# The state-space phase rewritten: in place in PSUM, unrolled slots, the D term on TensorE

## The edit

The start-up and the MLP phase stay, apart from a constant that is made at the start. In the state-space phase:

- All 16 chunks are unrolled into "slots"; every engine has one list per slot, and the next block's projection, convolution and turns are spread over the slots of the block before.
- The D term is left out of the scores. Three passes of x with a constant diagonal (skip_hi, skip_lo) add it into the bank of y.
- C is not scaled by exp(cs) any more. TensorE multiplies the state with the plain C into the bank of y, and VectorE scales that bank in place; GpSimd's product and its "lo" half go away.
- Decay, scores and gated y are worked on in place in PSUM. The "lo" half of the scores moves from GpSimd to VectorE.
- The convolution has its last tap and the bias made by ScalarE in the bank, and VectorE adds three taps there, the last of them writing to SBUF. The next projection into that bank waits for these taps, not for ScalarE's copy.
- The normalisation of x and the residual's scaling move from VectorE to ScalarE. The copy of x and B ahead of the turn goes away.

```diff
 TensorE
-                for n, (l, r) in enumerate(split_passes(xb_hi, xb_lo, att_hi, att_lo)):
-                    nc.tensor.matmul(p_y[:, :], l[:, q % 2, 0, :], flat(r[:, q % 2, :, :]), start=(n == 0), stop=False,
...
-                    for n, (l, r) in enumerate(split_passes(s_hi, s_lo, cp_hi, cp_lo)):
...
+            def project(j, g):
+                kind, col, _ = IN_GROUPS[g]
...
+                elif 3 <= g < 3 + CONV:
+                    t.wait_ge(s["tap"].sem, s["tap"].at(j, (TAPS - 1) * (g - 2)))
+                elif g >= 3 + CONV:
+                    t.wait_ge(s["in_out"].sem, s["in_out"].at(j, g - 1))
...
+            def from_state(i, q):
+                t.wait_ge(s["s_hi_made"].sem, s["s_hi_made"].at(i, q + 1))
+                t.wait_ge(s["s_lo_made"].sem, s["s_lo_made"].at(i, q + 1))
+                t.wait_ge(s["y_lo_made"].sem, s["y_lo_made"].at(i, q))
+                for h in range(HEADS):
+                    for n, (l, r) in enumerate(split_passes(s_hi, s_lo, c_hi, c_lo)):
+                        ins = nc.tensor.matmul(p_y[:, h * P:(h + 1) * P], l[:, q % 2, h, :], r[:, h, :],
+                                               start=(h == 0 and n == 0), stop=False, skip_group_check=True)
+                ins.then_inc(s["yo_ps"].sem, 1)
...
+            def straight(i, q):
+                t.wait_ge(s["xb_hi_made"].sem, s["xb_hi_made"].at(i, q + 1))
+                t.wait_ge(s["xb_lo_made"].sem, s["xb_lo_made"].at(i, q + 1))
+                t.wait_ge(s["yo_scaled"].sem, s["yo_scaled"].at(i, q + 1))
+                for l, r in split_passes(xb_hi, xb_lo, skip_hi, skip_lo):
+                    nc.tensor.matmul(p_y[:, :], l[:, q % 2, 0, :], flat(r[:, :, :]), start=False, stop=False,
...
+            def slot(i, q):
+                j, more = i + 1, i + 1 < BLOCKS
+                if q == 0:
+                    turn(j, 0)
+                cumulate(i, q)
+                turn_xb(i, q)
+                scores(i, q)
+                if q == 0:
+                    turn(j, 1)
+                from_state(i, q)
+                between(i, q)
+                if q == 0:
+                    turn(j, 2)
+                    turn(j, 3)
+                elif more:
+                    project(j, 3 * q - 1)
+                if (i, q) != FIRST:
+                    output(*prior(i, q))
                 if more:
+                    project(j, 3 * q)
+                if more and q == TILES - 1:
+                    project(j, 3 * q + 1)
+                straight(i, q)
+                new_state(i, q)
+                within(i, q)
+                if more and q == 0:
+                    turn_dt(j)
+                if more and q < TILES - 1:
+                    project(j, 3 * q + 1)
 ScalarE
+                    nc.scalar.copy(raw[:, n, :, TAPS - 1:], bank(g)[:, :].rearrange("p (b t) -> p b t", b=BATCH))
+                    nc.scalar.activation(bank(g)[:, :], bank(g)[:, :], ACT.Identity, bias=cb_sb[:, n:n + 1],
+                                         scale=cw_sb[:, n, TAPS - 1:TAPS]).then_inc(s["in_out"].sem, 1)
...
+                    nc.scalar.activation(xin[:, u, :], xin[:, u, :], ACT.Identity, bias=lz[:, 1, u:u + 1],
...
+                nc.scalar.activation(xr[:, u, :], xr[:, u, :], ACT.Identity, bias=keep[:, TILES + u:TILES + u + 1],
...
 GpSimd
-                nc.gpsimd.tensor_tensor(cp32[:, :, :], c_of(i, u), ecs[:, :, :], ALU.mult).then_inc(s["cp_made"].sem, 1)
...
-                nc.gpsimd.tensor_tensor(flat(cp_lo[:, q % 2, :, :]), flat(cp32[:, :, :]),
...
-                nc.gpsimd.tensor_tensor(flat(att_lo[:, q % 2, :, :]), flat(att32[:, :, :]),
...
 VectorE
+                out = sums if k < TAPS - 2 else cxs(j, n * BT, BT).rearrange("p (b t) -> p b t", b=BATCH)
+                nc.vector.scalar_tensor_tensor(out=out, in0=raw[:, n, :, k:k + CW], scalar=cw_sb[:, n, k:k + 1],
+                                               in1=sums, op0=ALU.mult, op1=ALU.add).then_inc(s["tap"].sem, 1)
...
+                nc.vector.tensor_tensor(p_y[:, :], p_y[:, :], flat(ecs[:, q % 2, :, :]), ALU.mult)\
+                    .then_inc(s["yo_scaled"].sem, 1)
...
+                nc.vector.tensor_tensor(p_s[:, :], p_s[:, :], flat(mix[:, :, :]), ALU.mult).then_inc(s["scored"].sem, 1)
...
-                for h in range(HEADS):
-                    ins = nc.vector.scalar_tensor_tensor(out=att32[:, h, :], in0=ident[:, :], scalar=head_sb[:, 1, h:h + 1],
-                                                         in1=att32[:, h, :], op0=ALU.mult, op1=ALU.add)
-                ins.then_inc(s["att_made"].sem, 1)
...
+            def slot(i, q):
+                j, more = i + 1, i + 1 < BLOCKS
+                c = more and 0 < q < TILES - 1
+                if q == 0:
+                    turn(j, 0)
+                    turn(j, 1)
+                if c:
+                    tap(j, 3 * q - 2, 0)
+                    tap(j, 3 * q - 2, 1)
+                scale_from_state(i, q)
+                if c:
+                    tap(j, 3 * q - 2, 2)
+                mix_decay(i, q)
+                weigh_x(i, q)
+                if q == 0:
+                    turn(j, 2)
+                score(i, q)
...
+                low_xb(i, q)
+                if (i, q) != FINAL:
+                    low_state(*following(i, q))
+                low_att(i, q)
...
+                update_state(i, q)
...
+                gate_y(i, q)
...
+                low_y(i, q)
...
```

More of the change, by code:

```diff
@@ L211, in cxs, with bank, xb_of @@
+        def bank(g):
+            return p_in[(g + 1) % 2]
         def cxs(i, first, count):
-            return cx[:, bass.ds((i % 2) * CX + first, count)]
+            return cx[:, (i % 2) * CX + first:(i % 2) * CX + first + count]
+        def xb_of(i, n, u):
+            return cxs(i, n * BT + u * P, P)
         def c_of(i, u):
@@ L230, in flat, with prior, following @@
             return v.rearrange("p h q -> p (h q)")
+        def prior(i, q):
+            return (i, q - 1) if q else (i - 1, TILES - 1)
+        def following(i, q):
+            return (i, q + 1) if q + 1 < TILES else (i + 1, 0)
         x_blocks = x.rearrange("(b i c p) d -> b i p c d", b=BATCH, i=BLOCKS, c=CPB)
+        FIRST, FINAL = (0, 0), (BLOCKS - 1, TILES - 1)
+        CHUNKS = [(i, q) for i in range(BLOCKS) for q in range(TILES)]
         @block.sync
@@ L268, in _ @@
                 load_xr(0, u)
[L270 to L273, removed]
-                else:
[L276 to L283, removed]
+            sp.wait_ge(s["zt_ps"].sem, s["zt_ps"].at(0))
+            load_x(1)
+            for i in range(BLOCKS):
+                sp.wait_ge(s["zt_ps"].sem, s["zt_ps"].at(i + 1))
+                if i + 2 < BLOCKS:
+                    load_x(i + 2)
+                elif i + 2 == BLOCKS:
+                    sp.dma_start(xin[:, :, :], h_scratch[0:TILES].rearrange("u p d -> p u d")).then_inc(x_in.sem, 16)
+                else:
                     for n, w in enumerate((gate, up)):
@@ L287, in body @@
                     sp.dma_start(ln2_first[:, :], ln2).then_inc(first_w_in.sem, 16)
[L288 to L295, removed]
+                for q in range(TILES):
+                    store_h(i, q)
+                    if i + 1 < BLOCKS:
+                        sp.wait_ge(h_out.sem, h_out.at(i, 16 * (q + 1)))
+                        load_xr(i + 1, ORDER[q])
             sp.wait_ge(h_out.sem, h_out.at(BLOCKS - 1))
@@ L320, in project @@
[L320 to L344, removed]
@@ new lines, in turn @@
+            def turn(j, u):
+                t.wait_ge(s["normed"].sem, s["normed"].at(j, u + 1))
+                if u == 0:
+                    t.wait_ge(s["in_out"].sem, s["in_out"].at(j - 1, NG - 1))
+                elif u == 1:
+                    t.wait_ge(s["in_out"].sem, s["in_out"].at(j - 1))
+                else:
+                    t.wait_ge(s["zt_lo_made"].sem, s["zt_lo_made"].at(j, u - 1))
+                for k in range(KD):
+                    ins = nc.tensor.transpose(turn_banks[u][:, k * P:(k + 1) * P], xin[:, u, k * P:(k + 1) * P], ident[:, :])
+                ins.then_inc(s["zt_ps"].sem, 1)
@@ new lines, in project @@
+            def project(j, g):
+                kind, col, _ = IN_GROUPS[g]
+                if g == 0:
+                    t.wait_ge(s["zt_lo_made"].sem, s["zt_lo_made"].at(j))
+                elif g == 2:
+                    t.wait_ge(s["dt_abs"].sem, s["dt_abs"].at(j))
+                elif 3 <= g < 3 + CONV:
+                    t.wait_ge(s["tap"].sem, s["tap"].at(j, (TAPS - 1) * (g - 2)))
+                elif g >= 3 + CONV:
+                    t.wait_ge(s["in_out"].sem, s["in_out"].at(j, g - 1))
+                n = 0
+                if kind == "dt":
+                    for z in (zt_hi, zt_lo):
+                        for k in range(KD):
+                            ins = nc.tensor.matmul(bank(g)[0:2 * HEADS, :], wdt[:, k, :], z[:, k, :],
```

(241 more changed lines are left out.)

560 lines of the change are left out of this document (191 added, 369 removed).

## What the kernel has to compute

```
h = layernorm(x); h = rmsnorm(h) * ln1            # 2 x 1024 tokens, 512 wide
z, xs, B, C, dt = split(h @ w_in.T)               # 512, 128, 128, 4*128, 4
xs, B, C = silu(conv4(xs, B, C) + conv_b)         # 4 taps along the tokens
dt = softplus(dt + dt_bias); a = dt * A; cs = cumsum(a) within each chunk of 128
L = tril(exp(cs[q] - cs[k]))
Y = ((C @ B.T) * L) @ (xs * dt)                   # within a chunk, 4 heads
Y += (C @ state) * exp(cs)                        # from the chunks before
state = exp(cs[-1]) * state + B.T @ (exp(cs[-1] - cs) * xs * dt)
Y += D * xs                                       # the D term
h = h_in + (Y * silu(z)) @ w_out.T                # then the MLP, the linear layer
```

## The kernel as it stood

| | |
|---|---|
| time, median of 3 runs | 983.73 us (980.9 to 984.41) |
| span of the profiled execution, its own time | 979.7 us |
| busy in the whole span | TensorE 85%, VectorE 64%, GpSimd 49%, ScalarE 34% |
| state-space phase without its start-up | 70 to 411 us |
| VectorE busy in 150 to 240 us and in 330 to 415 us | 77.85 of 90 us, 63.46 of 85 us |
| TensorE's longest wait by sum, 70 to 415 us | the in-projection, for ScalarE's emptying of a bank: 24.5 us |
| VectorE, first tap of the convolution (L848) | 18 times 728 ns |
| VectorE, copy of x and B ahead of the turn (L925) | 15 times 767 ns |

### Profiler output for the unedited kernel

One profiled execution on the slowest core, in us unless ns is written; L12 is line 12 of the kernel. 1 busy time (PEld: TensorE's weight loads), 2 busy tenths in 40 slices (PEclk: granted clock), 3 DMA queues, 4 the chain that ended last, 5 costly groups with the idle time before them and its releaser, 6 DMA issues.

```text
span 979.7 us, 11766 instructions
## 1 busy us (share of the span) xinstructions
PE 831.3 (85%) x3576; PEld 665.1 (68%) x3576; DVE 625.3 (64%) x983; ACT 335.4 (34%) x577; POOL 475.6 (49%) x519
## 2 busy tenths in 40 slices
PE   0867976987797768698999899999899998999945
PEld 0645764766475646576888788888688886888834
DVE  6687999699789988355445664534745437543374
ACT  2244335424432553132334233333333332332200
POOL 6067647454655668032425554542745445444323
PEclk9976988898799877798999999999999999999977
DMA  6100020010001002493001010010100010000101
GB/s 237 44 1 1 14 73 12 33 65 21 21 21 65 22 22 76 143 365 126 12 1 43 3 63 23 22 33 32 64 16 27 11 54 31 13 11 23 54 0 43
DMA packets 29388, 47.51 MB, mean 48 GB/s; under 512 B 3104, under 2 KB 11296, under 8 KB 29344
## 3 DMA queue, kind: packets, MB, share of 16 engines
q1 hardware_dynamic: 29344, 46.97, 13.9%
HBM read 38.57 MB, written 8.39 MB: 48 GB/s over the span
## 4 chain that ended last, share of the span: by engine, by line
PE 47%; DVE 4%; SPq 3%; issue 2%; POOL 1%; DMA 1%; ACT 0%; POOLq 0%; DVEq 0%
PE p_u L1314 14%; PE p_m L1328 14%; PE p_g L1314 13%; PE p_f L1305 3%; SPq L1236 2%; SPq L1238 1%; DVE bn L1587 1%; DVE hr L1593 1%; DMA hz<-h_scratch 1%; PE p_f L1382 1%; PE p_x L1287 1%; PE p_x L1296 1%; POOL scl L1491 0%; POOL w_gu L1572 0%; DVE m L1695 0%
## 5 line engine op out<-in xcount | busy, mean ns | idle before, releaser
L1500 POOL TENSOR_TENSOR split_a<-w_gu,split_a 128x512 fp32r<-128x512 f32 x108 | 163.4, 1533 | 185.4 <-ACT split_a L1406 185.4
L1314 PE MATMUL p_g<-turned_hi,split_a 128*128 128x512 f32 (+1 forms) x448 | 153.9, 405 | 15.7 <-issue 9.7
L1314 PE MATMUL p_u<-turned_hi,split_a 128*128 128x512 f32 (+1 forms) x448 | 149.5, 395 | 6.3 <-DVE m L1695 6.3
L1695 DVE TENSOR_TENSOR m<-p_u,g 128x512 f32<-128x512 f32 x56 | 38.6, 690 | 147.9 <-PE p_u L1314 147.8
L1314 PEld LDWEIGHTS p_g<-turned_hi,split_a 128*128 128x128 f32 x448 | 85.8, 191 | 35.9 <-issue 11.9
L1444 ACT CAST m_hi<-m 128x512 fp32r<-128x512 f32 x56 | 34.8, 621 | 204.0 <-DVE m L1695 204.0
L1314 PEld LDWEIGHTS p_u<-turned_hi,split_a 128*128 128x128 f32 x448 | 85.2, 190 | 26.1 <-DVE m L1695 8.3
L341 PE MATMUL p_in<-turned_hi,split_a 128*128 128x512 f32 x160 | 69.6, 435 | 25.4 <-ACT raw L504 24.5
L1314 PE MATMUL p_g<-turned_lo,split_a 128*128 128x512 f32 (+1 forms) x224 | 88.7, 396 | 0.0
L1314 PE MATMUL p_u<-turned_lo,split_a 128*128 128x512 f32 (+1 forms) x224 | 88.2, 394 | 0.0
L1328 PE MATMUL p_m<-split_a,m_hi 128*128 128x512 f32 x224 | 87.3, 390 | 0.7 <-DVE split_b L1606 0.7
(11 more groups left out here) (244 smaller groups left out, 1831.9 us busy)
## 6 DMA issues: line engine op xcount, KB each, us to landing
xin<-x SPq DMA_DIRECT2D x8, 512.0 KB, 4.5
xr<-x SPq DMA_DIRECT2D x16, 256.0 KB, 2.6
h_scratch<-xr SPq DMA_DIRECT2D x16, 256.0 KB, 2.0
hr<-h_scratch SPq DMA_DIRECT2D x4, 1024.0 KB, 5.7
x<-x SPq DMA_DIRECT2D x8, 512.0 KB, 3.8
w_gu<-gate SPq DMA_DIRECT2D x7, 512.0 KB, 9.5
w_gu<-up SPq DMA_DIRECT2D x7, 512.0 KB, 10.2
w_dn<-down SPq DMA_DIRECT2D x7, 512.0 KB, 9.9
```

The lines of the kernel that those rows point to most:

```text
L1314: ins = nc.tensor.matmul(bank[:, :], l[:, f % 2, k, which, :], zts(r, j, k * BT, BT), start=(n == 0), stop=(n == 3 * KD - 1))
L1500: ins = nc.gpsimd.tensor_tensor(gu_lo[:, f % 2, :, w, :], w_gu[:, :, w, cols], gu_hi[:, f % 2, :, w, :].bitcast(F32), ALU.subtract)
L1695: nc.vector.tensor_tensor(m32[:, :], p_u[:, :], g32[:, :], ALU.mult).then_inc(s["m_made"].sem, 1)
```

## Measured

Change in run time: -5.4%.

The changed kernel takes 929.9 us (median of 4 runs, 928.74 to 930.77) against 983.36 us before: a ratio of 0.946, 95% interval 0.9442 to 0.9477, or 53 us less. The prediction was 925 us with a range of 898 to 955. The profiled execution has a span of 928.9 us. The MLP phase's first pass on TensorE starts at 353.7 us instead of 408.7, so the state-space phase and its start-up are 55.0 us shorter; the rest is 571.0 us long before and 575.2 us after, so the two profiled spans differ by 50.8 us. In all nine traces of this case the rest takes 570 to 573 us behind the old order and 572 to 576 us behind the new one: some 3 us of the gain are given back there, and no run shows why.

A forecast was written before the change was run, and what follows sets the result against it. The prediction took VectorE and its chains to bound the state-space phase, then TensorE: 222 us for twelve chunks, 50 for the last block and some 5 make about 280 instead of 341 us, so 925 us, range 898 to 955.

The forecast's parts named there:

- So VectorE, with the chains that pass through it, bounds this phase: State-space phase before the change: VectorE, busy 286.87 of 341 us, and the chains through it set the phase's length.
- VectorE loses the D term (43.3 us): State-space phase: the largest item in VectorE's forecast relief, 43.3 us of busy time.
- Neither comes near the end: State-space phase: ScalarE gains about 1.3 us a chunk, GpSimd loses about 4 us; neither was expected to limit.
- Twelve chunks of 18.5 us: First three blocks: TensorE's passes with stalls and clock dips take 18.5 us a chunk, 222 us in all.
- 50 us for the last block: Last block, no projection to do: four chunks as a chain through all engines, about 12 us each, 50 us.
- 280 us from 70 us to the MLP phase: Whole state-space phase: about 280 us instead of 341, with some 5 us for the diagonal and the edges.
- VectorE's busy time, forecast at about 205 us: State-space phase: VectorE's work left after its losses and 22 us of added operations, about 205 us, 13 us a chunk.
- TensorE as the new limit: First three blocks: TensorE becomes the limit, about 60 passes a chunk, about 16.5 us at full clock.
- The 2 us a chunk for stalls: First three blocks: allowance for stalls and clock dips that takes TensorE's chunk from about 16.5 to 18.5 us.
- The feared case: Projections wait for VectorE's taps, TensorE's clock stays at half: 22 us or more a chunk, about 995 us; slower: chance 0.06.

## Looking back

### Why the time was right and the reason only half right

**The main cause.** The kernel went from 983.4 to 929.9 us because TensorE stands still less and runs at a higher clock. Over the three blocks that project another block it took 215.4 us instead of 266.4: 36 us of that is idle time that went (49.5 to 13.2 us), and 15 us is busy time (216.94 to 202.18 us, for 45 more instructions), at a granted clock of 0.97 instead of 0.86. Two things bring this about. One is less work on VectorE, worth 17 to 25 of the 53 us: with the D term's products moved off VectorE (passes of the same size on TensorE, the D term itself not computed) and the normalisation and the residual's scaling moved to ScalarE, but the old order kept, the kernel took 958.2 us, 25 less; with the products, the residual's scaling and three of the five normalisations put back on VectorE in the changed kernel it took 947.3 us, 17 more. The other, 28 to 36 us, is the new order with what belongs to it: with that load on VectorE and some 57 us of extra work on GpSimd too, the changed kernel took 956.0 us, still 27 less than before. In the old order, with VectorE relieved, TensorE comes to the edge between two blocks and finds little to do: in one stretch of 32 us it was busy for 23.24 us, waiting for x to be normalised and for banks to be emptied, and the granted clock was 0.81 there and 0.77 in the 18 us behind it, that is at the half level (1.2 GHz) for part of the time. With the next block's projections and turns spread over the chunks it was busy for 32.8 of 34 us there, at a clock of 1.00. At the three edges together its idle time is 25 us in the one and 6 us in the other, which is most of the difference in idle time between these two kernels.

**"So VectorE, with the chains that pass through it, bounds this phase": the step that failed.** The prediction read VectorE's 84% of busy time, with the others far below it, as the limit, and so took all the relief as gain until TensorE became the limit. It held for about half: the relief without the new order brought VectorE to 67% of the phase and gave 25 us, not 53. An engine can be busy for 84% of a stretch and still set only a part of its length, when other waits end last as soon as its own are gone. TensorE's longest wait by sum in the kernel before, 24.5 us for ScalarE's emptying of a bank, did hang on VectorE: with the D term alone taken off VectorE it fell to 1.9 us. With all the relief in the old order, the largest group left was TensorE's wait at the block edges for the emptying of other banks by ScalarE, 13.9 us in four waits.

**"VectorE loses the D term (43.3 us)": right as a busy time, wrong as a price.** Moved alone, in the old order, it was worth 18 us (965.1 us). In the new order, with the D term back on VectorE, the kernel took 930.9 us: the move that gives the change its name is then worth 1 us, within the noise. There the products work in place on the scores in PSUM and take 350 ns each (348 to 356), where the same products of 128x128 between SBUF tiles took 338 to 1374 ns: 338 to 342 where GpSimd ran nothing beside them. The 43.3 us, against 18.1 in PSUM, had some 25 us of waiting in it. The Trainium skill ("SBUF — State Buffer", Who interferes with whom) says that a VectorE instruction with two SBUF inputs contends with a GpSimd instruction that reads SBUF, and that one with at most one SBUF input does not, outside its two-port modes; the trace agrees, with 338 to 1374 ns for the one and 348 to 356 ns for the other.

**"Neither comes near the end", of ScalarE and GpSimd: wrong for GpSimd.** The prediction gave GpSimd's relief no value. GpSimd was idle for more than half of the changed kernel's phase, yet 57 us of added work on it, which nothing waited for, made the kernel 16 us slower (946.1 us). It worked through VectorE: six dependent operations on 16 columns took 6.72 us where they took 3.68, and TensorE's wait behind them grew from 2.36 to 6.68 us. In the kernel before, the same operations took 174 to 179 ns each, with nothing on GpSimd beside them; what GpSimd lengthened there were the D term's products. So how much of the gain comes from the three operations a chunk that left GpSimd is not shown.

**The sum.** Twelve chunks of 18.5 us were forecast and 18.1 measured; 50 us for the last block and 54.6 measured; 280 us from 70 us to the MLP phase, and 283.7 measured. VectorE's busy time, forecast at about 205 us, was 194.53. TensorE as the new limit, at about 16.5 us a chunk with stalls on top, was right: in the three blocks it is busy for 16.8 us a chunk and idle for 1.1. The time came out because the sum counts TensorE's passes and does not ask what removes the waits: the relief alone would have fallen short of it by 33 us (958.2 against 925). The 2 us a chunk for stalls were read from no row; that they came so close is luck. The feared case, projections held back by VectorE's taps in PSUM, cost 3.4 us in all. Not forecast was an 11.3 us gap of TensorE ahead of the first chunk, which the old order filled; the first chunk's products of y start no later for it (90.5 us, 91.5 before).

**What stays open.** The unrolling is not part of the gain as far as can be told (958.6 us with the loop unrolled, 958.2 without). Which part of the rest makes the 28 to 36 us, the list of each chunk, the taps in PSUM, the shorter chain through C or GpSimd's lighter load, was not taken apart; the trace puts it in the three blocks with projections, and most of TensorE's idle time at their edges.

### What to carry to other kernels

A high busy share names a suspect, not the limit: look at which waits end last where the stretch is longest, at the seams between blocks above all, before the relief of a busy engine is counted as gain. When work moves off an engine, ask how much of its busy time is work: the same operation on a PSUM operand, or without GpSimd beside it, may cost half. And give TensorE an independent batch of passes between two links of a chain, since a gap can be paid for twice: after the wait of 3.51 us at a block edge passes of 512 columns took 0.63 us instead of 0.40 for some 4 us more.

### What the runs showed that was not expected

Very short VectorE operations suffer most beside GpSimd, where both inputs lie in SBUF. The 128x16 operation of the dt series takes 174 to 178 ns undisturbed; with the added work on GpSimd the median of 24 was 962 ns and its longest 1211 ns, about as long as one of GpSimd's 128x512 operations (1.0 to 1.5 us). That is up to seven times as long; the D term's 128x128 products took up to four times as long. A series of such operations is best put where GpSimd rests, as these six were in the kernel before.
